# A sandwich block's softmax: one maximum for each pair of score banks, joined every two units

### What does this kernel compute?

```python
x = x + _layernorm(attn(_layernorm(x)))
x = x + _layernorm(ffn(_layernorm(x)))

# attn
scores = jnp.einsum('bhqd,bhkd->bhqk', q, k) / jnp.sqrt(jnp.float32(D_HEAD))
probs = jax.nn.softmax(scores, axis=-1)
values = jnp.einsum('bhqk,bhkd->bhkd', probs, v)   # no contraction over k: v times the column sums of probs
out = jnp.einsum('bsf,fh->bsh', values, w_o)
```

### What was edited?

Each pair of banks gets its own negated maximum, and its exponential is taken with it, with no maximum over the row. Every two units (a batch) VectorE takes the row's maximum from the pairs' maxima and the differences (`below_row_max`), ScalarE takes the exponential of these 4 numbers a row (`corrections`), and VectorE makes from them and the pairs' sums one factor for each pair (`factors`). Scaling goes by pair with its factor, in two instructions of half the width. ScalarE scales unit r-3 in slot r (r-2 before). ScalarE's exponential of pair 1 of a unit now stands in the next slot. TensorE makes output rows of the slots 0, 4, 8, 12 and the turning of the column sums between the two score pairs. VectorE does its other work before or between the two maxima. GpSimd quantises feed-forward weights and splits value and output weights at the start of a head and not in its middle. The buffers are dealt out in another order, and the load of w2 waits for a later point.

```diff
-    BUF = [2, 3, 4, 5, 6, 0, 1, 2, 3, 4, 5, 6, 0, 1, 4, 5]
+    BUF = [0, 1, 2, 3, 4, 0, 5, 6, 1, 3, 2, 0, 4, 5, 6, 3]
...
@@ gpsimd
-            def head(h, par, first=False, last_but_one=False, last=False, quantises=None):
-                    if u == 3 and not first:
-                        pool.wait_ge(c_added, h)
-                        split_value_output(h, par)
-                    if u == 7 and quantises:
-                        quantises()
+                if quantises:
+                    quantises()
+                if not first:
+                    pool.wait_ge(c_added, h)
+                    split_value_output(h, par)
                 for u in BY_DMA_LAST if last else BY_DMA:
+                    scale(h, u)
...
@@ tensor, slot
-                for j in range(2):
-                    scores(h, par, r, j)
-                if r % 4 == 0:
...
+                scores(h, par, r, 0)
+                if r % 4 == 0 and not h0 and (r > 0 or not isinstance(h, int) or h > 1):
+                    pe.wait_ge(y_used, YS * (h - 1) + (2 * c - 1))
+                    output((2 * c - 1) % YS, 1 - par if r else par, ps_x[:, X_ROWS, :])
+                if r == TURN_SLOT and not h0:
+                    turn_columns(h - 1)
+                scores(h, par, r, 1)
...
@@ scalar, slot
-                if r - 2 in (BY_ACT_LAST if last else BY_ACT):
-                    scale_unit(h, r - 2, last)
-                exp_unit(h, r, last)
+                if not (h0 and r == 0):
+                    exp_pair(h if r else h - 1, (r - 1) % UNITS, 1, last)
+                if r % 2 == 0 and not (h0 and r == 0):
+                    corrections(h if r else h - 1, (r // 2 - 1) % BATCHES)
+                if r - 3 in (BY_ACT_LAST if last else BY_ACT):
+                    scale_unit(h, r - 3)
+                exp_pair(h, r, 0, last)
...
@@ vector
             def pair_max(n, r, j):
                 dve.wait_ge(s_ready, 2 * n + j + 1)
-                dve.tensor_reduce(qmax[:, r % 2, j:j + 1], score_pair(r, j), AX_X, ALU.max).then_inc(qmax_done, 1)
-
-            def row_max(n, r):
-                dve.wait_ge(qmax_done, 2 * n + 2)
-                dve.tensor_reduce(negmax[:, r % 2:r % 2 + 1], qmax[:, r % 2, :], AX_X, ALU.max,
+                dve.tensor_reduce(negmax[:, r % 4, j:j + 1], score_pair(r, j), AX_X, ALU.max,
                                   negate=True).then_inc(max_ready, 1)
...
+            def below_row_max(h, b):
+                n = BATCHES * h + b
+                units = slice(2 * b % 4, 2 * b % 4 + 2)
+                dve.wait_ge(max_ready, 4 * n + 4)
+                dve.tensor_reduce(row_negmax[:, b % 2, :], negmax[:, units, :], AX_X, ALU.min).then_inc(sum_step, 1)
+                dve.wait_ge(sum_step, 4 * n + 1)
+                dve.tensor_tensor(below_max[:, b % 2, :, :], row_negmax[:, b % 2, :].unsqueeze(2).broadcast_to([P, 2, 2]),
+                                  negmax[:, units, :], ALU.subtract).then_inc(below_ready, 1)
+
+            def factors(h, b):
+                n = BATCHES * h + b
+                units = slice(2 * b % 4, 2 * b % 4 + 2)
+                dve.wait_ge(exp_done, 4 * n + 4)
+                dve.wait_ge(correction_ready, n + 1)
+                dve.tensor_tensor(corrected[:, :, :], rowsum[:, units, :], correction[:, b % 2, :, :],
+                                  ALU.mult).then_inc(sum_step, 1)
+                dve.wait_ge(sum_step, 4 * n + 2)
+                dve.tensor_reduce(total[:, :], corrected[:, :, :], AX_X, ALU.add).then_inc(sum_step, 1)
+                dve.wait_ge(sum_step, 4 * n + 3)
+                dve.reciprocal(rinv[:, :], total[:, :]).then_inc(sum_step, 1)
+                dve.wait_ge(sum_step, 4 * n + 4)
+                slots = slice(2 * b % RING, 2 * b % RING + 2)
+                dve.tensor_tensor(factor[:, slots, :], correction[:, b % 2, :, :],
+                                  rinv[:, :].unsqueeze(2).broadcast_to([P, 2, 2]), ALU.mult).then_inc(factor_ready, 1)
...
@@ vector, slot
-                pair_max(n, r, 0)
-                pair_max(n, r, 1)
...
-                row_max(n, r)
-                if not (h0 and r == 0):
-                    row_sum(n - 1, (r - 1) % UNITS)
...
+                pair_max(n, r, 0)
+                if r % 4 == 0 and not h0 and (r > 0 or not isinstance(h, int) or h > 1):
+                    add_rows(h - 1 if r else h - 2, (2 * c - 1) % YS)
+                if r == TURN_SLOT and not h0:
+                    copy_columns(h - 1)
+                if r % 2 == 0 and not (h0 and r == 0):
+                    factors(h if r else h - 1, (r // 2 - 1) % BATCHES)
+                pair_max(n, r, 1)
+                if r % 2:
+                    below_row_max(h, r // 2)
```

More of the change, by code:

```diff
@@ L73, in sandwich_block @@
     BUFS = 7
-    BUF = [2, 3, 4, 5, 6, 0, 1, 2, 3, 4, 5, 6, 0, 1, 4, 5]
-    BUF_LAST = [2, 3, 4, 5, 6, 2, 3, 4, 5, 6, 2, 3, 4, 5, 6, 2]
+    BUF = [0, 1, 2, 3, 4, 0, 5, 6, 1, 3, 2, 0, 4, 5, 6, 3]
     BY_ACT = [0, 2, 4, 6, 8, 10, 12]
@@ L84, in sandwich_block @@
     ADDS = SCALES - 1
-    GROUPS = 2 + len(BY_PE)
     RING = 8
+    BATCHES = UNITS // 2
     def ring_pair(r, j):
@@ L91, in sandwich_block, with before_in_buffer @@
     SUM_PAIR = (2 * SUM_SLOT + 2) % PAIRS
-    def before_in_buffer(r, last):
-        mine = BUF_LAST if last else BUF
+    def before_in_buffer(r):
         for d in range(1, UNITS + 1):
-            u = (r - d) % UNITS
-            if (mine if r >= d else BUF)[u] == mine[r]:
-                return u, r - d < 0
+            if BUF[(r - d) % UNITS] == BUF[r]:
+                return (r - d) % UNITS, r - d < 0
     with ExitStack() as ctx:
@@ L145, in sandwich_block @@
         b2 = sb("b2", [P, HID])
-        qmax = sb("qmax", [P, 2, 2])
-        negmax = sb("negmax", [P, 2])
-        rowsum = sb("rowsum", [P, 2, 2])
+        negmax = sb("negmax", [P, 4, 2])
+        rowsum = sb("rowsum", [P, 4, 2])
+        row_negmax = sb("row_negmax", [P, 2, 2])
+        below_max = sb("below_max", [P, 2, 2, 2])
+        correction = sb("correction", [P, 2, 2, 2])
+        corrected = sb("corrected", [P, 2, 2])
         total = sb("total", [P, 2])
-        rinv = sb("rinv", [P, RING])
+        rinv = sb("rinv", [P, 2])
+        factor = sb("factor", [P, RING, 2])
         stats = sb("stats", [P, BT, 6])
@@ L208, in sandwich_block @@
         s_ready = sem("s_ready")
-        qmax_done = sem("qmax_done")
         max_ready = sem("max_ready")
         exp_done = sem("exp_done")
-        rinv_ready = sem("rinv_ready")
+        below_ready = sem("below_ready")
+        correction_ready = sem("correction_ready")
+        factor_ready = sem("factor_ready")
         c_added = sem("c_added")
@@ L330, in _ @@
             sp.dma_start(k_lo[:, 0, :].bitcast(F32), w_quantised[0][1]).then_inc(w1_loaded, 16)
-            sp.wait_ge(c_added, LAST)
+            sp.wait_ge(c_added, LAST + BY_PE_LAST.index(11) + 1)
             sp.dma_start(w2_hi[:, :, :].bitcast(F32).rearrange("p f d -> p (f d)"), w_quantised[1][0]).then_inc(w2_loaded, 16)
@@ L415, in quantise, with scale, add_by_dma @@
                                quantised[:, :, 0:width].bitcast(F32)).then_inc(quantised_stored, 16)
-            def add_by_dma(h, u, buf):
+            def scale(h, u):
+                ready, read = BATCHES * h + u // 2 + 1, h
+                if u == BY_DMA[0]:
+                    wait_apart((factor_ready, ready), (dma_sum_read, read))
+                else:
+                    wait_apart((factor_ready, ready))
+                for j in range(2):
+                    half = slice(j * PAIR, (j + 1) * PAIR)
+                    pool.tensor_scalar(dma_sum[:, half] if u == BY_DMA[0] else probs[:, BUF[u], half], probs[:, BUF[u], half],
+                                       factor[:, u % RING, j:j + 1], 1.0, ALU.mult, ALU.mult).then_inc(pool_scaled, 1)
+            def add_by_dma(h, u):
                 i = BY_DMA.index(u)
-                scaled, added = SCALES * h + i + 1, 16 * (ADDS * h + i - 1)
+                scaled, added = 2 * (SCALES * h + i + 1), 16 * (ADDS * h + i - 1)
                 if i > 1:
@@ L423, in add_by_dma, with add_scaled @@
                     wait_apart((pool_scaled, scaled))
-                pool.dma_start(dma_sum[:, :], probs[:, buf[u], :], accum_op=ALU.add).then_inc(dma_added, 16)
-            def add_scaled(h, u, buf):
+                pool.dma_start(dma_sum[:, :], probs[:, BUF[u], :], accum_op=ALU.add).then_inc(dma_added, 16)
+            def add_scaled(h, u):
                 i = BY_ACT.index(u)
-                pool.wait_ge(act_scaled, SCALES * h + i + 1)
+                pool.wait_ge(act_scaled, 2 * (SCALES * h + i + 1))
                 need(pool, pool_added, ADDS * h + i - 1)
-                pool.tensor_tensor(pool_sum[:, :], probs[:, buf[u], :], pool_sum[:, :], ALU.add).then_inc(pool_added, 1)
+                pool.tensor_tensor(pool_sum[:, :], probs[:, BUF[u], :], pool_sum[:, :], ALU.add).then_inc(pool_added, 1)
```

(110 more changed lines are left out.)

5 lines of the change are left out of this document (removed).

### Where does the old version spend its time?

One profiled execution on the slowest core, in us unless ns is written; L12 is line 12 of the kernel. 1 busy time (PEld: TensorE's weight loads), 2 busy tenths in 40 slices (PEclk: granted clock), 3 DMA queues, 4 the chain that ended last, 5 costly groups with the idle time before them and its releaser, 6 DMA issues. The chain is left out here.

```text
span 1470.8 us, 20160 instructions
## 1 busy us (share of the span) xinstructions
PE 1317.0 (90%) x6514; PEld 1020.0 (69%) x6514; DVE 1046.6 (71%) x2025; ACT 949.6 (65%) x1439; POOL 961.8 (65%) x556
## 2 busy tenths in 40 slices
PE   5889789898989989998989999899989899997998
PEld 4667667676767767676767767676767677665987
DVE  7777658587776868686867768686867778577863
ACT  2777657576776757576766767576767677563442
POOL 4484948668594949587684949496775958440543
PEclk9999989999999999999999999999999999998999
DMA  2462434435252525344352534344443525531000
GB/s 97 93 147 43 115 65 96 102 79 119 57 111 57 111 58 114 82 93 104 78 115 43 121 61 107 64 104 93 93 104 64 106 59 115 165 65 44 23 22 30
DMA packets 32211, 125.67 MB, mean 85 GB/s; under 512 B 3344, under 2 KB 15504, under 8 KB 19728
## 3 DMA queue, kind: packets, MB, share of 16 engines
q0 software_dynamic: 14656, 101.72, 33.7%
q1 hardware_dynamic: 17488, 23.21, 4.9%
HBM read 21.11 MB, written 6.29 MB: 19 GB/s over the span
## 5 line engine op out<-in xcount | busy, mean ns | idle before, releaser
L978 DVE TENSOR_REDUCE qmax<-ps_s 128x1 f32<-128x1024 f32 x512 | 625.9, 1223 | 347.3 <-PE ps_s L516 327.7
L803 ACT ACTIVATE probs<-ps_s,negmax 128x1024 f32<-128x1024 f32 x512 | 566.4, 1114 | 390.9 <-DVE negmax L982 320.7
L516 PE MATMUL ps_s<-k_hi,q_hi 128*128 128x512 f32 x1024 | 426.4, 416 | 114.1 <-ACT probs L803 109.3
L430 POOL TENSOR_TENSOR pool_sum<-probs,pool_sum 128x2048 f32<-128x2048 f32 x93 | 454.9, 4891 | 0.0
L516 PE MATMUL ps_s<-k_hi,q_lo 128*128 128x512 f32 x1024 | 405.3, 396 | 0.0
L516 PE MATMUL ps_s<-k_lo,q_hi 128*128 128x512 f32 x1024 | 405.2, 396 | 0.0
L516 PEld LDWEIGHTS ps_s<-k_hi,q_hi 128*128 128x128 f32 x1024 | 194.5, 190 | 236.2 <-ACT probs L803 138.0
L439 POOL TENSOR_SCALAR probs<-probs,rinv 128x2048 f32<-128x2048 f32 x93 | 193.1, 2077 | 120.1 <-DVE rinv L989 119.5
L516 PEld LDWEIGHTS ps_s<-k_hi,q_lo 128*128 128x128 f32 x1024 | 195.2, 191 | 43.7
L516 PEld LDWEIGHTS ps_s<-k_lo,q_hi 128*128 128x128 f32 x1024 | 195.5, 191 | 32.3
L812 ACT ACTIVATE probs<-probs,rinv 128x2048 f32<-128x2048 f32 x93 | 186.9, 2009 | 0.0
(11 more groups left out here) (131 smaller groups left out, 1868.3 us busy)
## 6 DMA issues: line engine op xcount, KB each, us to landing
dma_sum<-probs POOLq DMA_DIRECT2D x93, 1024.0 KB, 7.0
wqk_raw<-in_w_qk SPq DMA_DIRECT2D x16, 256.0 KB, 2.6
w_quantised<-quantised POOLq DMA_DIRECT2D x14, 256.0 KB, 2.7
ffn_raw<-in_w SPq DMA_DIRECT2D x9, 256.0 KB, 3.3
acc<-in_x SPq DMA_DIRECT2D x4, 512.0 KB, 6.0
wv_raw<-in_w_v SPq DMA_DIRECT2D x16, 128.0 KB, 2.0
wo_raw<-in_w_o SPq DMA_DIRECT2D x16, 128.0 KB, 2.0
x_stage<-in_x SPq DMA_DIRECT2D x4, 512.0 KB, 4.2
```

Source lines behind the costliest of these rows:

```text
L430: pool.tensor_tensor(pool_sum[:, :], probs[:, buf[u], :], pool_sum[:, :], ALU.add).then_inc(pool_added, 1)
L516: ins = pe.matmul(ps, a, b, start=first and i == 0, stop=last and i == n - 1)
L803: act.activation(probs[:, b, j * PAIR:(j + 1) * PAIR], score_pair(r, j), ACT.Exp, bias=negmax[:, r % 2:r % 2 + 1], scale=1.0, accum_out=ro ...
L978: dve.tensor_reduce(qmax[:, r % 2, j:j + 1], score_pair(r, j), AX_X, ALU.max).then_inc(qmax_done, 1)
```

### What were the times without the change?

| | before |
|---|---|
| median of 3 runs | 1471.55 us (1471.11 to 1472.43) |
| profiled execution's own time | 1472.49 us |
| its span | 1470.8 us |
| TensorE (PE) busy | 1317.0 us, 90% |
| VectorE (DVE) busy | 1046.6 us, 71% |
| GpSimd (POOL) busy | 961.8 us, 65% |
| ScalarE (ACT) busy | 949.6 us, 65% |
| mean granted TensorE clock | 0.976 |

### What happened to the run time?

New time over old: 1.0394, so slower.

| | before | after |
|---|---|---|
| median | 1471.99 us (1471.11 to 1473.67) | 1531.74 us (1526.22 to 1551.61) |
| ratio after / before | | 1.0394, 95% interval 1.0372 to 1.0417 |
| profiled execution's own time | 1472.49 us | 1526.22 us |
| its span | 1470.8 us | 1524.5 us |
| TensorE busy | 1317.0 us, 90% | 1299.0 us, 85% |

The change made the kernel 3.9% slower. One execution of the changed kernel (1551.61 us) was in a slower state, at a granted clock of 0.964, and is left out of the ratio, as is one of a later run (1534.26 us). VectorE was expected to do about the same work and is busy 193 us longer.

The account below looks back on a forecast made before the run. TensorE was taken to set the head stage's pace, losing about 10 of 81 us a head to waits. Fifteen heads times 5.5 us saved, plus 1 us at the end: 1471.55 - 82 + 1 = 1390 us, range 1355 to 1440.

Parts of the forecast that it names:

- Added is little: about the same number of small VectorE instructions: Claimed the change adds little work: similar small VectorE instructions, one small exponential every two units, perhaps 3 us ScalarE a head.
- The other part of that sum: On ScalarE, one small exponential every two units and a second fixed cost per halved scaling: perhaps 3 us a head.
- The way to the other side: Between VectorE's two maxima, factor instructions waiting for ScalarE's corrections could stall VectorE and slow the kernel; slower: 0.11.
- the four dependent instructions of the factors: VectorE instructions between its two maxima, said to wait for ScalarE's corrections, which stand behind an exponential.
- the strong form: VectorE stalls 1 us more than is saved every two units, 8 us a head: about 1590 us; slower: 0.11.
- the mild one: A milder VectorE stall in the head stage, 1 us a head net: 1487 us; slower: 0.11.
- this circle: VectorE's factors wait for ScalarE's corrections, behind an exponential, and stand between VectorE's maxima; 1 to 8 us a head.
- The gain that was forecast: In the head stage, a head falls from 81 to 75 to 76 us; fifteen heads give about 82 us.
- two waits: ScalarE's waits for the row maximum, 20 us a head, mostly going, and for GpSimd's addition, 4 us a head, going.

### Why was the prediction wrong?

The prediction was 1390 us, with a range of 1355 to 1440, a gain of 82 us; measured were 1531.74 us, 3.9% slower than before.

**The main cause.** The change brings three small VectorE instructions every two units that read two tensors from SBUF: the difference of the maxima, the product of sums and corrections, and the factors. When they meet one of GpSimd's long additions (4.6 us each) they do not finish before it does. In VectorE's order the next maximum stands behind them, then the exponential, then the score banks that TensorE needs. The product took 1111 ns and the difference 719 ns in the mean, against minima of 146 and 161; the factors took 210 ns. With all three brought into forms that read one SBUF tensor (the difference inside ScalarE's exponential), and the order kept, the kernel took 1353.56 us: 178 us less than the changed kernel, and 8.0% less than the kernel before. The reverse agrees: 382 useless products from two SBUF tensors, added to the kernel before, took it from 1472 to 1741.9 us; the same products from one tensor left it at 1470.8 us.

**The step that failed: "Added is little: about the same number of small VectorE instructions".** The count was right, the inference was not. The small instructions of the kernel before are reductions and reciprocals, which read one tensor and took 143 to 167 ns each. The new ones have the same size and other operands. By their own work they would be about 0.15 us each. Measured were (1111 - 152) x 128 = 123 us of waiting for the product alone and (719 - 163) x 128 = 71 us for the difference (152 ns is the product's mean with one input, 163 ns the difference's median), together 12 us a head. The prediction had put a head at 75 to 76 us; it took 87 (133 maxima in 360 us, 32 to a head), with the loop's gaps below in it. The other part of that sum held: a small exponential and the halved scalings were put at 3 us of ScalarE a head, and ScalarE was busy 41.5 us longer, 2.6 us a head.

**The way to the other side.** The prediction named, as its rival, a stall of VectorE by the four dependent instructions of the factors, with 8 us a head (1590 us) as the strong form and 1 us a head (1487 us) as the mild one. The place was right in part: the product is the first of these four, the difference is not among them. The mechanism was not: it was put on VectorE's wait for ScalarE's corrections, and that wait is 3.8 us in the whole run. The other half of this circle, ScalarE's wait for the difference, was 36.5 us. While its small instructions wait for GpSimd, VectorE waits for no semaphore; it counts as busy, which is why its share rose from 71 to 81% with about the same work.

**The gain that was forecast appears once the waits are gone, larger than forecast.** With the two-input forms replaced, a head takes 74.0 us (147 maxima in 340 us), against 81 before and 75 to 76 predicted, and TensorE is busy 97% of the stretch from 500 to 700 us. The whole gain is 119 us where 82 were predicted, and 1353.56 us lies just below the range. The prediction rested it on two waits. ScalarE's wait for maxima was 320.7 us before, 235.9 us after the change and 72.9 us with one-input forms. ScalarE's wait for GpSimd's addition was 58.1 us between 145 and 1200 us before and is not listed among the waits after. How the gain divides between them, and what the other moves in the same change gave, was not tried.

**A term that was not in the sum: the loop's back edge.** In the changed kernel VectorE idles 8.3 us at five turns of the loop, its instructions arriving about when a 1 MB transfer that started just before is done; before, the gap was 4.0 us where it was seen. Writing the loop out removed the gaps (42.2 us to 0.7 us) and took the time from 1531.74 to 1504.17 us. The Trainium skill says ("Runtime: NRT & Kernel Launch", section "Instruction fetch mechanics") that a taken branch whose target isn't in the window forces a DMA fetch before execution goes on; the trace agrees, with three packets of the instruction queue 2 to 4 us ahead of VectorE's return. That they come late because of the transfer is read from their order in time and was not isolated. With one-input forms and the loop kept, VectorE's gaps were 2.9 to 3.1 us (15.7 us in all), so a part of the 178 us of the main cause is this loss too.

**What TensorE's new order did.** With output rows and the turning of the column sums put back behind both score pairs, and nothing else, the changed kernel was 80 us slower (1612.23 us). The difference of the maxima then met GpSimd's additions more often: 1992 ns in the mean, and 58 long ones of 128 where there had been 18. With one-input forms the old order took 1357.14 us and the new one 1353.56 us. The 96.7 us that TensorE spent waiting for additions of rows were mostly a symptom of VectorE's lateness: they fell to 57.4 us with the loop written out and to 32.1 us with one-input forms.

### What carries over to other kernels?

Cost a new small VectorE instruction by where its operands lie, not by its size: with two SBUF tensors it can last until the GpSimd instruction under way ends (up to 5.5 us here), and everything behind it on VectorE waits too. Where GpSimd is at work most of the time (65% of the span here), lay the operands side by side and reduce over them, or give one of them to ScalarE as bias or scale. When an engine's busy time rises without more work, look at the spread of single groups (minimum, median, maximum) and compare their ends with the other engines' ends.

### What did the runs show of the hardware that was not expected?

- A product of 4 numbers a partition from two SBUF tensors took from 142 ns to 5.5 us (152 ns the median, 1093 ns the mean of 382), ending within 0.05 us of GpSimd's instruction in the two cases shown. In the changed kernel all 78 products and differences over 0.3 us between 145 and 1300 us ended within 0.04 us of one of GpSimd's additions. A multiplying reduction over adjacent pairs does the same in 140 to 156 ns, beside the same GpSimd work.
- A scalar column in SBUF did not act as such a second input: the addition of rows (PSUM tensor, SBUF tensor, SBUF column) stayed at 468 to 486 ns, with many of them inside GpSimd's additions.
- The loss is sensitive to position: one reordering on TensorE and VectorE, with the same instructions, moved the mean of the difference from 719 to 1992 ns and the time by 80 us.
- A loop's back edge cost VectorE 4.0 us where it was seen in the kernel before, 8.3 us in the changed one, and 2.9 to 3.1 us in the changed one with one-input forms.
